# Selective scan: inputs of the recurrence for states 3 and 9 move to other engines

**Profile.** One profiled execution on the slowest core, in us unless ns is written; L12 is line 12 of the kernel. 1 busy time (PEld: TensorE's weight loads), 2 busy tenths in 40 slices (PEclk: granted clock), 3 DMA queues, 4 the chain that ended last, 5 costly groups with the idle time before them and its releaser, 6 DMA issues. The chain is left out here.

```text
span 28715.8 us, 561453 instructions
## 1 busy us (share of the span) xinstructions
PE 24266.6 (85%) x162116; PEld 18790.8 (65%) x162116; DVE 26960.2 (94%) x27371; ACT 25337.8 (88%) x50927; POOL 22334.4 (78%) x10462
## 2 busy tenths in 40 slices
PE   7999778888888888888888888888888888888877
PEld 4666337777777777777777666666666666666665
DVE  6999779999999999999999999999999999999988
ACT  6777449999999999999999999999999999999963
POOL 2111009999999999999999988989889999999974
PEclk8999989999999999999999999999999999999998
DMA  4111333333333333333333333333333333333346
GB/s 162 40 38 38 117 132 116 117 116 117 116 117 116 117 117 116 116 115 117 117 117 117 125 125 124 128 125 127 126 126 128 125 127 126 127 127 125 127 155 197
DMA packets 1634542, 3419.42 MB, mean 119 GB/s; under 512 B 262496, under 2 KB 854880, under 8 KB 1625576
## 3 DMA queue, kind: packets, MB, share of 16 engines
q1 hardware_dynamic: 1542632, 3210.00, 33.8%
q0 software_dynamic: 23552, 168.85, 1.4%
q10 hardware_dynamic: 67584, 33.56, 0.4%
HBM read 2890.26 MB, written 521.67 MB: 119 GB/s over the span
## 5 line engine op out<-in xcount | busy, mean ns | idle before, releaser
L1242 POOL TENSOR_TENSOR sc_hC<-sc_h,sc_Cb 128x1024 f32<-128x1024 f32 x8192 | 19201.1, 2374 | 2097.1 <-DVE sc_h L1392 2080.5
L1392 DVE TENSOR_TENSOR_SCAN sc_h<-sc_dA,sc_h,sc_b_ps 128x512 f32<-128x512 f32 x16256 | 19418.4, 1259 | 327.1 <-ACT sc_dA L1314 127.3
L1314 ACT ACTIVATE sc_dA<-sc_dt,sc_A 128x512 f32<-128x512 f32 x16384 | 10650.4, 712 | 0.0
L1325 ACT ACTIVATE sc_bT_s<-sc_duT,sc_BT 128x256 f32<-128x256 f32 x24576 | 10422.2, 498 | 139.5 <-PE sc_b_ps L1478 120.5
L1499 PE MATMUL sc_y_ps<-sc_ident,sc_hC 128*128 128x128 f32 x65536 | 9039.4, 285 | 192.4 <-DVE sc_yo L1403 102.2
L1478 PE MATMUL sc_b_ps<-sc_ident,sc_bT_s 128*128 128x128 f32 x49152 | 7221.8, 287 | 2262.0 <-DVE sc_h L1392 1371.1
L1478 PEld LDWEIGHTS sc_b_ps<-sc_ident,sc_bT_s 128*128 128x128 f32 x49152 | 5566.7, 145 | 4416.8 <-DVE sc_h L1392 2881.9
L1499 PEld LDWEIGHTS sc_y_ps<-sc_ident,sc_hC 128*128 128x128 f32 x65536 | 7965.5, 148 | 597.1 <-issue 473.2
L1490 PE MATMUL sc_f_ps<-sc_xd,sc_by_rows 16*128 16x512 f32 x3072 | 1768.7, 656 | 1068.7 <-DVE sc_dt L1362 1016.9
L1378 DVE TENSOR_TENSOR sc_b_ps<-sc_du,sc_f_ps 128x1024 f32<-128x1024 f32 x1536 | 1887.9, 1229 | 411.5 <-issue 225.5
L400 POOL TENSOR_TENSOR at_inverse_wide<-at_inverse,at_ones 128x128 f32<-128x128 f32 x512 | 205.5, 401 | 2075.9 <-DVE at_inverse L634 2075.9
(11 more groups left out here) (158 smaller groups left out, 21246.5 us busy)
## 6 DMA issues: line engine op xcount, KB each, us to landing
sc_Cb<-C_scratch SPq DMA_DIRECT2D x4096, 512.0 KB, 3.7
sc_u<-u_scratch SPq DMA_DIRECT2D x512, 512.0 KB, 4.9
y_scratch<-sc_yo SPq DMA_DIRECT2D x512, 512.0 KB, 3.3
sc_yp<-y_scratch SPq DMA_DIRECT2D x256, 512.0 KB, 4.0
u_scratch<-cv_us POOLq DMA_DIRECT2D x32, 2048.0 KB, 7.2
u_scratch<-cv_uc POOLq DMA_DIRECT2D x32, 2048.0 KB, 6.6
ou_ya<-y_scratch SPq DMA_DIRECT2D x128, 512.0 KB, 4.5
ou_yb<-y_scratch SPq DMA_DIRECT2D x128, 512.0 KB, 5.5
```

The source lines that it names most:

```text
L1242: nc.gpsimd.tensor_tensor(hC[:, n % NH, :, :], h[:, n, :, :], Cb[:, piece % NC, n % QS, :].unsqueeze(1).to_broadcast([P, 2, T]), ALU.mult)\
L1314: ins = nc.scalar.activation(dA[:, n % ND, half, :], dt[:, tile.j, half, :], ACT.Exp, scale=A[:, tile.k, half, n:n + 1])
L1325: ins = nc.scalar.activation(bT_s[:, (tile.j * PER_S + at) % 2, c, :], duT[:, tile.j, c, :], ACT.Copy, scale=BT[:, tile.j, c, n:n + 1])
L1392: nc.vector.tensor_tensor_scan(tile.along(h[:, n, half, :]), tile.along(dA[:, n % ND, half, :]), tile.along(b_ps[:, n % 2, half, :]), star ...
```

**Old kernel.**

| | before |
|---|---|
| median of 3 runs | 28736.1 us (28734.59 to 28761.28) |
| profiled execution, its own time | 28718.56 us |
| its span | 28715.8 us |
| VectorE (DVE) busy | 26960.2 us (94%) |
| ScalarE (ACT) busy | 25337.8 us (88%) |
| TensorE (PE) busy | 24266.6 us (85%) |
| GpSimd (POOL) busy | 22334.4 us (78%) |
| mean granted TensorE clock | 0.947 |

**Reference program.**

```python
def step(h, inp):
    ut, dt, bt, ct = inp
    dA = jnp.exp(dt[..., None] * A4)                            # the decay
    h = dA * h + (dt * ut)[..., None] * bt[:, :, None, :]       # the input of the recurrence
    y = jnp.einsum('bkdn,bkn->bkd', h, ct)
    return (h, y)
```

**Patch.** The letters of states 3 and 9 are exchanged for others: state 3 goes from V to S, state 9 from S to G. VectorE then makes the inputs of states 1 and 10, GpSimd those of 5 and 9, and ScalarE those of the other twelve, as many as before. Counts, semaphore targets and the selector rows of `sel` follow from the string.

```diff
-    WAYS = "SVSVSGSSSSVSSSSS"
+    WAYS = "SVSSSGSSSGVSSSSS"
     by_scalar = [n for n in range(NS) if WAYS[n] == "S"]
     by_pool = [n for n in range(NS) if WAYS[n] == "G"]
     by_vector = [n for n in range(NS) if WAYS[n] == "V"]
```

**Forecast.** With the loop of waits no longer binding, engine loads remain: VectorE 44.9 - 1.27 = 43.6 us, plus about 0.2 of waits, 1.0 less per tile. Over 512 tiles, 510 us off 28,736 gives about 28,230 us, range 28,050 to 28,560.

**Outcome.** Run time went down by 3.4%.

| | before | after |
|---|---|---|
| median | 28741.25 us (28734.59 to 28761.28) | 27769.47 us (27765.57 to 27775.83) |
| ratio to before | | 0.9659, 95% interval 0.9645 to 0.9674 |
| span of the profiled execution | 28715.8 us | 27768.6 us |
| VectorE busy | 26960.2 us | 26333.7 us |
| ScalarE busy | 25337.8 us | 25211.4 us |

What follows compares the result with a forecast made beforehand.

Steps and rivals of the forecast that it cites:

- a tile period of 44.9 us for all 512 tiles: Selective scan: period between two like VectorE runs in the second direction, 44.9 us, about 44.6 tiles in 2,000 us.
- About 43.8 to 43.9 us after: Scan tile period after the change: VectorE's 43.6 us plus small new waits of around 0.2 us.
- The loads forecast for ScalarE and GpSimd: Per scan tile after the change: ScalarE 43.2 us, GpSimd 41.2 + 1.9 = 43.1 us.
- The loop of two waits over states 4 to 15 binds before: ScalarE's 0.75 us wait at state 4 and VectorE's 0.40 us at state 15 close a loop that should stop binding.
- The way to the other side: TensorE's late transposes for states 2, 3, 4 stall VectorE 1.5 us per tile, about 28,850 us; chance of slower 0.10.
- the forecast of 1.0: Scan: 1.0 us less per tile, 510 us over 512 tiles.

**Why the prediction was right on the change and wrong on its size.**

The measured outcome, 972 us less where 510 were forecast, has two causes. The larger is the one forecast: VectorE gives up one product a tile, 1.2 to 1.3 us of its busy time (per tile 43.9 to 42.7 us in the second direction, 43.9 to 42.6 in the fourth), and GpSimd takes a state from ScalarE so that ScalarE does not become the limit. It takes both: state 3 moved alone gave 28337.25 us, with ScalarE busy for 99.8% of 2,000 us in the second direction, and state 9 moved alone gave 28774.33 us, no change against the 28775.32 us of before timed beside it. The second cause is not in the change's work at all. Before, VectorE's loop of the third and fourth direction had its code loaded anew in each iteration, with a pause at the loop's seam, where one iteration gives way to the next; with five instructions fewer in each loop and the loops at other places this ended. With the old work and VectorE's code merely moved by 20 instructions the kernel took 28492.79 us, 282 us less (236 to 331 by the interval), and the packets of the queue that carries instructions fell from 692 to 83. What is left to the moved work is 28492.79 - 27769.47 = 723 us, 1.4 us a tile (690 us, if the 282 are taken from the 972, since before itself was 34 us slower beside the moved code). State 3 alone, which ended the loading too, gave 156 us of it.

Point by point:

- **The step that failed: a tile period of 44.9 us for all 512 tiles, and with it nothing for the code loading.** The period was read between two like runs of scans in one tile of the second direction. Counted by instructions, that direction took 45.3 us on average, and the third and fourth 46.3 and 46.1; the mean of the four is 45.7. Times 512 that base error of 0.8 us is 410 us, most of what the forecast of 510 us lacked to 972. About 0.5 of the 0.8 us is the loading (with the code moved the third and fourth direction took 1.2 and 0.8 us less); the rest is that the one tile was 0.4 us shorter than the mean of its direction. The count of tiles in 2,000 us was too high with it, 44.6 where 1721 / 39 gives 44.1, and the loads read from it too low: 43.9 us of VectorE, 43.6 of ScalarE, 41.6 of GpSimd.
- **"About 43.8 to 43.9 us after" held, in part by luck.** The four directions average 43.8 us. The loads forecast for ScalarE and GpSimd, 43.2 and 43.1 us, came within 0.2 us: both are 43.3 us in the fourth direction (1990.45 and 1991.86 of 2000 us, at 43.5 us a tile). VectorE's, 44.9 - 1.27 = 43.6, took the old period with its waits for a load; it measured 42.6 us there, so VectorE no longer leads. And the average hides two directions at 44.1 us and two at 43.5 to 43.6.
- **"The loop of two waits over states 4 to 15 binds before" was not shown.** ScalarE's wait of 0.75 us at state 4 went, but VectorE's 0.40 us for the decay at state 15 is still there after, in the second direction. And taking state 9 from ScalarE alone, which shortens that loop by 1.7 us, left the time where it was: ScalarE then waited for its buffers instead (90.5 us in 2,000, 18.7 before).
- **The way to the other side, that late transposes stall VectorE by 1.5 us a tile, did not come.** In the second direction VectorE waited 12.6 us for transposed inputs in 2,000 us before, 3.5 us after. Its wait for the summed y grew from 11.2 to 29.1 us in the same stretch, 0.4 us a tile.
- **The code loading was missed**, though the row of the instruction queue (692 packets) and 37.9 us of VectorE's idle time put down to "issue" (time in which it waited for nothing that the profile shows) in 2,000 us of the fourth direction both stood in the profile before.

The last point has a rule beside it. The Trainium skill, "Runtime: NRT & Kernel Launch", section "Instruction fetch mechanics", says that a taken branch to a place outside of the sequencer's window of two pages makes it fetch the page before it goes on. The traces agree that VectorE stands still at the branch: about 2 us at the first instruction behind it in the third direction of before, 4.0 us in the moved changed kernel. The same section gives pages of 16 KiB, 256 instructions. The traces show packets of 8,192 bytes, and 16 KiB pages can't explain which loops were hit: in the built program VectorE's loops of before end at instructions 1980, 2621, 3264 and 3907, with 263, 264, 266 and 266 in them. A loop of 266 reaches into a third page of 256 only if it starts in the last nine places of a page; the last two cannot both do that, since they lie 643 apart, and 643 is 131 more than two pages. With pieces of 128 (8,192 bytes at the built program's 64 an instruction), and if 64 to 66 other instructions stand ahead of the program, just those two touch four pieces, none of the changed kernel's does (258 to 261 in a loop), and none after the shift by 20; when the changed kernel was moved by 40, that arithmetic named the third direction alone, and it was the one that slowed, by 277 to 311 us in all. The arithmetic fits all these runs, but it is an inference: the 64 to 66 are what the loops of before demand and were counted nowhere, and how many pieces the engine holds was not measured by itself.

Open: why the first two directions are 0.6 us a tile slower than the last two after the change. With the code of before moved all four took 45.1 to 45.3 us, so the moved work was worth 1.1 us in the first two, the forecast of 1.0, and about 1.7 in the last two, more than the product itself. The first two alone have the matmuls that add D times u on TensorE, and ScalarE waits there for its buffers (31.0 us in 2,000 against 8.1); that they are the reason was not tried.

**What to carry to other kernels.**

Take a period from counts over a long stretch of every stage, not from one well-formed iteration: instructions in a window divided by instructions per tile would have shown the two slower directions at once. When a change alters the number of instructions in a loop, or ahead of it, look at the instruction queue and at "issue" idle times at the loop's seam: code that lay badly made up 282 of the 972 us here, and satisfied waits put once ahead of the loop test it without touching the work. Where several engines are nearly full, moving work may pay only if the engine that receives it can hand something on: with the code loading set aside, the halves of this change alone gave 156 us and nothing, both together about 700.

**What the runs showed of the hardware that was not expected.**

A loop of 266 instructions on VectorE, with 62 iterations a direction, was loaded again in each iteration or not at all, by where it lay: 20 instructions ahead of it, executed once, were worth 282 us of 28,775. The cost of a reload was not constant: about 2.1 us of idle per iteration in the third direction of before, 2.8 in the fourth (1.8 ahead of the first product and about 1 ahead of the next scan), and 4.0 us of idle, 4.5 to 5.0 us of time, in the moved changed kernel.
